# Delta rule attention: another order of the next unit's scaled keys, compact copies, value products and inverse products

### Which function is being tuned?

```python
def _L3_attn_ref(hidden_states, w_qkvz, w_ba, conv_w, A_log, dt_bias, norm_weight, w_out):
    import jax, jax.numpy as jnp
    import numpy as np
    from jax import lax
    B, S, HID = (4, 256, 256)
    NH, DK, DV = (32, 64, 64)
    KDIM, VDIM = (NH * DK, NH * DV)
    CONV_DIM = 2 * KDIM + VDIM
    K_CONV = 4
    EPS = 1e-06

    def _l2norm(x):
        return x * lax.rsqrt(jnp.sum(x * x, -1, keepdims=True) + EPS)
    Bsz, Sl, _ = hidden_states.shape
    qkvz = (hidden_states @ w_qkvz.T).reshape(Bsz, Sl, NH, 2 * DK + 2 * DV)
    q, k, v, z = jnp.split(qkvz, [DK, 2 * DK, 2 * DK + DV], axis=-1)
    ba = (hidden_states @ w_ba.T).reshape(Bsz, Sl, NH, 2)
    b, a = (ba[..., 0], ba[..., 1])
    mixed = jnp.concatenate([q.reshape(Bsz, Sl, -1), k.reshape(Bsz, Sl, -1), v.reshape(Bsz, Sl, -1)], -1)
    mixed = jnp.swapaxes(mixed, 1, 2)
    mixed = lax.conv_general_dilated(mixed, conv_w, (1,), [(K_CONV - 1, 0)], dimension_numbers=('NCH', 'OIH', 'NCH'), feature_group_count=CONV_DIM)
    mixed = jnp.swapaxes(mixed, 1, 2)
    qf, kf, vf = jnp.split(mixed, [KDIM, 2 * KDIM], axis=-1)
    q = qf.reshape(Bsz, Sl, NH, DK)
    k = kf.reshape(Bsz, Sl, NH, DK)
    v = vf.reshape(Bsz, Sl, NH, DV)
    g = -jnp.exp(A_log) * jax.nn.softplus(a + dt_bias)
    beta = jax.nn.sigmoid(b)
    q = _l2norm(q) * DK ** (-0.5)
    k = _l2norm(k)
    qs = jnp.moveaxis(q, 1, 0)
    ks_ = jnp.moveaxis(k, 1, 0)
    vs = jnp.moveaxis(v, 1, 0)
    gs = jnp.moveaxis(g, 1, 0)
    bs = jnp.moveaxis(beta, 1, 0)

    def step(Sstate, xs):
        q_t, k_t, v_t, g_t, b_t = xs
        Sstate = Sstate * jnp.exp(g_t)[..., None, None]
        kv = jnp.einsum('bhk,bhkv->bhv', k_t, Sstate)
        delta = (v_t - kv) * b_t[..., None]
        Sstate = Sstate + k_t[..., :, None] * delta[..., None, :]
        o_t = jnp.einsum('bhk,bhkv->bhv', q_t, Sstate)
        return (Sstate, o_t)
    S0 = jnp.zeros((Bsz, NH, DK, DV), q.dtype)
    _, o = lax.scan(step, S0, (qs, ks_, vs, gs, bs))
    o = jnp.moveaxis(o, 0, 1)
    var = jnp.mean(o * o, -1, keepdims=True)
    o = o * lax.rsqrt(var + EPS) * norm_weight * jax.nn.sigmoid(z)
    return o.reshape(Bsz, Sl, VDIM) @ w_out.T
```

### What does the change do?

The scaled copies of the keys move: the copy for the values (into vk) is made first and in two halves, one from each bank, beside the squares of the keys, which are taken in two halves too; the copy into ka stays behind the sum of squares. TensorE does the second value product ahead of the second key product. ScalarE makes the compact copies of nT (into y) before it copies mT, the outputs of t are copied in two pieces around the squares of the keys, and GpSimd makes its quarter of y before it gates the outputs. VectorE convolves f's last kind between the two decayed halves, and turns the diagonals before the first state. The inverse's products, from inverse_y to inverse_above, stand one slot later, turn_values too; the four output projections get other banks and slots. The diff, without the names of the semaphores and what stands in start and end:

```diff
--- before.py
+++ after.py
...
-        POUT = (B3 + 1, A3, A3, B3)
+        POUT = (B3 + 1, B3 + 1, A3, A3)
...
-            def solve(f, t=None):
+            def last_quarter(f, t=None):
+
+                n = f[0]
+                pool.wait_ge(sqa, 2 * t[0] + 2) if t else pool.wait_ge(db_d, 2 * n + 2)
+                pool.wait_ge(nt_d, 2 * n + 2)
+                pool.tensor_tensor(y[quarter(3), :, :], nT[quarter(3), :, side(3)], one(3), ALU.mult).then_inc(nc3_d, 1)
+                pool.wait_ge(nc3_d, n + 1)
+
+            def solve(f):
 
                 n = f[0]
                 c = Chain(pool, sub, SUBS * n)
                 eye = ct[:, EYE3]
-                pool.wait_ge(rz, 2 * t[0] + 2) if t else pool.wait_ge(db_d, 2 * n + 2)
-                pool.wait_ge(nt_d, 2 * n + 2)
-                pool.tensor_tensor(y[quarter(3), :, :], nT[quarter(3), :, side(3)], one(3), ALU.mult).then_inc(nc3_d, 1)
-                pool.wait_ge(nc3_d, n + 1)
                 pool.wait_ge(eg_p, 2 * n + 2)
                 c.link(pool.tensor_tensor(xb, eye, eye, ALU.mult))
                 pool.wait_ge(nd_d, n + 1)
...
@@ -2408,9 +2413,12 @@
                     scaled(f)
                 if t:
                     squares(t)
+                if f:
+                    last_quarter(f, t)
+                if t:
                     gated(t)
                 if f:
-                    solve(f, t)
+                    solve(f)
                     sided(f)
                 if p:
...
-                if t:
-                    hold(xa, 4 * n)
                 if f:
                     hold(ev, 6 * f[0] + 6)
                     hold(x_d, 2 * n + 2)
                     turn_keys(f)
                     hold(y4_d, 2 * n + 2)
+                    if t:
+                        hold(xa, 4 * n)
                     decay(f)
                 hold(xtx, 4 * n + 4)
                 hold(xt_d, 2 * n + 2)
@@ -2645,12 +2653,12 @@
                     hold(cv_d, 9 * f[0] + 6)
                     hold(dec_d, 2 * f[0] + 2)
                     key_products(f, 0)
-                if f:
-                    hold(k_ev, f[0] + 1)
-                    key_products(f, 1)
                 if t:
                     hold(sqo_d, 2 * n)
                 values_and_keys(1)
+                if f:
+                    hold(k_ev, 3 * f[0] + 3)
+                    key_products(f, 1)
                 key_sums(0)
                 key_sums(1)
...
-                    if c == 8 and f:
+                    if c == 8 and t:
+                        pe.wait_ge(xa, 4 * n + 1)
+                        project_out(t, 1)
+                    if c == 9 and f:
                         hold(ev, 6 * p[0] + 4) if p else hold(lnd, 2 * t[0] + 2)
                         turn_values(f)
-                    if c == 9 and f:
+                    if c == 10 and f:
                         if p:
-                            pe.wait_ge(xa, 4 * n + 1) if t else pe.wait_ge(ev, 6 * p[0] + 2)
+                            pe.wait_ge(xa, 4 * n + 2) if t else pe.wait_ge(ev, 6 * p[0] + 2)
                         hold(zv, 2 * n + 2)
                         inverse_y(f, (lambda k: project(p, 4, k)) if p else None)
-                    if c == 10 and t:
+                    if c == 11 and t:
                         pe.wait_ge(v_ev, f[0] + 1) if f else pe.wait_ge(lnd, 2 * t[0] + 2)
-                        project_out(t, 1)
-                    if c == 11 and f:
+                        project_out(t, 2)
+                    if c == 12 and f:
                         hold(v_ev, f[0] + 1)
-                        hold(ev, 6 * p[0] + 5) if p else hold(xa, 4 * n + 1)
+                        hold(ev, 6 * p[0] + 5) if p else hold(xa, 4 * n + 2)
                         inverse_z(f, (lambda k: project(p, 5, k)) if p else None)
-                    if c == 12:
+                    if c == 13:
                         if t:
-                            pe.wait_ge(xa, 4 * n + 2)
+                            pe.wait_ge(xa, 4 * n + 3)
                         if f:
-                            inverse_zt(f, (lambda k: out_part(t, 2, k)) if t else None)
+                            inverse_zt(f, (lambda k: out_part(t, 3, 0) if k == 0 else None) if t else None)
                         elif t:
-                            project_out(t, 2)
-                    if c == 13:
+                            out_part(t, 3, 0)
+                    if c == 14:
                         if f:
                             inverse_below(f)
                         if t:
-                            pe.wait_ge(ev, 6 * p[0] + 6) if p else pe.wait_ge(zv, 2 * n + 2)
-                            project_out(t, 3)
-                    if c == 14 and f:
+                            out_part(t, 3, 1)
+                    if c == 15 and f:
                         inverse_above(f)
...
             def key_squares(f):
                 n = f[0]
-                act.wait_ge(trk, n + 1)
-                act.activation(flat(ksq[:]), ps[:, B3:B3 + 2, :].rearrange("p a n -> p (a n)"), ACT.Square).then_inc(ksq_d, 1)
+                for a in range(2):
+                    act.wait_ge(k_ev, 3 * n + 1) if a else act.wait_ge(trk, n + 1)
+                    act.activation(flat(ksq[:])[:, half(a)], ps[:, B3 + a, :], ACT.Square).then_inc(ksq_d, 1)
...
+                if t:
+                    outputs(t, 0)
                 if f:
                     key_squares(f)
+                if t:
+                    outputs(t, 1)
+                if f:
                     decays(f)
-                if t:
-                    outputs(t)
                 parts(0)
                 parts(1)
                 if f:
+                    compacted(f)
                     act.wait_ge(sse_d, f[0] + 1)
                 for g in range(2):
                     act.wait_ge(wk, 2 * n + g + 1)
                     act.activation(parted(mT[:, grp(g), :]), wide(UW[g])[:, :, :, 0, :], ACT.Copy).then_inc(mt_d, 1)
                 if f:
-                    compacted(f)
                     decays_upto(f)
...
-            def outputs(t):
+            def outputs(t, a):
 
                 n = t[0]
                 chunks = lambda v, a: v.rearrange("p (j a n) -> p a j n", a=2, n=CH3)[:, a]
-                for a in range(2):
-                    act.wait_ge(o_p, NC3 * n + NC3)
-                    src = ps[:, C3 + a, :].rearrange("p (j n) -> p j n", n=CH3)
-                    act.activation(chunks(o[:], a), src, ACT.Copy).then_inc(o_d, 1)
-                    act.activation(chunks(sqo, a), src, ACT.Square).then_inc(sqo_d, 1)
+                act.wait_ge(o_p, NC3 * n + NC3)
+                src = ps[:, C3 + a, :].rearrange("p (j n) -> p j n", n=CH3)
+                act.activation(chunks(o[:], a), src, ACT.Copy).then_inc(o_d, 1)
+                act.activation(chunks(sqo, a), src, ACT.Square).then_inc(sqo_d, 1)
...
-                dve.wait_ge(ksq_d, n + 1)
+                for a in (1, 0):
+                    dve.wait_ge(trk, n + 1) if a else dve.wait_ge(ksq_d, 2 * n + 1)
+                    dve.tensor_tensor(parted(vk[:, b, :, 1, :])[:, a], turned(B3)[:, a], by_parity(scal(eg, pr, b))[:, a], ALU.mult).then_inc(k_ev, 1)
+                dve.wait_ge(ksq_d, 2 * n + 2)
                 c.link(dve.tensor_reduce(each(ssr[:]), flat(ksq[:]).rearrange("p (a j n) -> p a j n", a=2, n=HALF), AX.X, ALU.add))
...
-                dve.tensor_tensor(parted(ka[b][:, :, 0, :]), turned(B3), by_parity(kds[:]), ALU.mult).then_inc(kd_d, 1)
-                dve.tensor_tensor(parted(vk[:, b, :, 1, :]), turned(B3), by_parity(scal(eg, pr, b)), ALU.mult).then_inc(k_ev, 1)
+                dve.tensor_tensor(parted(ka[b][:, :, 0, :]), turned(B3), by_parity(kds[:]), ALU.mult).then_inc(k_ev, 1)
...
                 if f:
-                    convolve(f, 6)
                     keys(f)
                     decayed(f, 0)
                     decayed_pairs(f, 0)
+                    convolve(f, 6)
                     decayed(f, 1)
                     decayed_pairs(f, 1)
                 for g in range(2):
                     dve.wait_ge(mt_d, 2 * n + g + 1)
                     dve.wait_ge(qe_d, 2 * n + g + 1)
                     dve.tensor_tensor(parted(pT[:, grp(g), :]), wide(UW[g])[:, :, :, 1, :], parted(qe[b][:, grp(g), :]), ALU.add).then_inc(pt_d, 1)
+                if f:
+                    diagonals(f)
+                    gather(f)
                 for q in range(NC3 - 1):
                     dve.wait_ge(s_p, (NC3 - 1) * n + q + 1)
                     if q == 0:
@@ -3132,39 +3151,34 @@
                         last = dve.scalar_tensor_tensor(out=st[:, q + 1, :], in0=st[:, q, :], scalar=scal(gcs, pr, b)[:, q:q + 1],
                                                         in1=ps[:, D3 + q % 2, 0:HALF], op0=ALU.mult, op1=ALU.add)
                     last.then_inc(s_d, 1)
-                    if f and q == 0:
-                        diagonals(f)
-                        gather(f)
```

(47 more changed lines are left out.)

### What did one profiled run look like?

One profiled execution on the slowest core, in us unless ns is written; L12 is line 12 of the kernel. 1 busy time (PEld: TensorE's weight loads), 2 busy tenths in 40 slices (PEclk: granted clock), 3 DMA queues, 4 the chain that ended last, 5 costly groups with the idle time before them and its releaser, 6 DMA issues. The chain is left out here.

```text
span 4963.5 us, 109754 instructions
## 1 busy us (share of the span) xinstructions
PE 4176.8 (84%) x45077; PEld 2501.2 (50%) x45136; DVE 2315.9 (47%) x3897; ACT 1697.6 (34%) x2637; POOL 1268.4 (26%) x1757
## 2 busy tenths in 40 slices
PE   7789759999975876778899779889888888888869
PEld 3333645445533643445655455555555555555546
DVE  5942244334443233341233256666666666666641
ACT  2057121221221112323111245555445554555432
POOL 2000110000005041230000044445544445455412
PEclk8689669999986995888899779999999999999979
DMA  1000000000002430000100000000000000000000
GB/s 44 1 1 1 27 33 0 10 10 0 3 29 86 139 96 22 0 1 22 52 0 1 10 5 9 9 8 9 9 8 8 9 8 8 8 8 8 5 15 18
DMA packets 37945, 91.88 MB, mean 19 GB/s; under 512 B 6992, under 2 KB 27251, under 8 KB 33998
## 3 DMA queue, kind: packets, MB, share of 16 engines
q1 hardware_dynamic: 27150, 69.45, 4.1%
q0 software_dynamic: 6144, 11.62, 0.8%
q10 hardware_dynamic: 4224, 4.19, 0.3%
HBM read 69.96 MB, written 20.45 MB: 18 GB/s over the span
## 5 line engine op out<-in xcount | busy, mean ns | idle before, releaser
L2457 PE MATMUL ps<-h_normT,h_w 128*128 128x512 f32 (+1 forms) x1008 | 473.5, 578 | 45.3 <-DVE h_xx L3057 35.0
L2993 DVE SCALAR_TENSOR_TENSOR h_cv<-h_raw,h_cw,h_cv 128x1023 f32<-128x1023 f32 (+2 forms) x288 | 371.4, 1299 | 21.3 <-ACT h_cv L2825 19.3
L3132 DVE SCALAR_TENSOR_TENSOR h_st<-h_st,d_gcs,ps 128x64 f32<-128x64 f32 x448 | 124.4, 278 | 486.7 <-PE ps L2752 486.2
L2824 ACT ACTIVATE h_raw<-ps 128x512 f32<-128x512 f32 x192 | 114.1, 594 | 494.0 <-PE ps L2457 493.2
L877 PE MATMUL ps<-a_probT,a_v 128*128 128x512 f32 x512 | 233.4, 616 | 25.1 <-DVE a_probT L939 25.1
L2358 POOL TENSOR_TENSOR h_gm<-h_gm,h_tmp 128x15 f32<-128x15 f32 (+7 forms) x480 | 240.7, 501 | 37.6
L2457 PEld LDWEIGHTS ps<-h_normT,h_w 128*128 128x128 f32 x1008 | 179.4, 210 | 140.2 <-issue 120.7
L854 PE MATMUL ps<-a_qkT 128*128 128x512 f32 x512 | 230.0, 593 | 3.1 <-DVE a_v L930 3.1
L2357 POOL TENSOR_TENSOR h_tmp<-h_gm 128x15 f32<-128x15 f32 (+7 forms) x480 | 203.4, 424 | 96.3 <-DVE h_gm L3044 61.2
L2752 PEld LDWEIGHTS ps<-h_st,h_mT 64*64 64x64 f32 x1792 | 94.5, 138 | 238.4 <-issue 231.1
L1922 PE MATMUL ps<-h_normT,e_wgu 128*128 128x512 f32 (+1 forms) x448 | 202.8, 596 | 4.9 <-DMA e_wd<-in_e_wd 3.7
(11 more groups left out here) (524 smaller groups left out, 9401.5 us busy)
## 6 DMA issues: line engine op xcount, KB each, us to landing
m_wgu<-in_m_wgu SPq DMA_DIRECT2D x8, 1408.0 KB
h_w<-in_d_w SPq DMA_DIRECT2D x48, 128.0 KB
m_wd<-in_m_wd SPq DMA_DIRECT2D x8, 704.0 KB
m_rows_in<-r_zero SPq DMA_DIRECT2D x4, 1024.0 KB
e_xe<-m_rows_in SPq DMA_DIRECT2D x8, 512.0 KB
m_rows_out<-e_y ACTq DMA_DIRECT2D x8, 512.0 KB
e_wgu<-in_e_wgu SPq DMA_DIRECT2D x1, 3520.0 KB
a_t_raw<-in_t_w SPq DMA_DIRECT2D x4, 768.0 KB, 4.3
```

What stands on the lines that cost most here:

```text
L2457: last = pe.matmul(ps[:, PROJ[m], lo:hi], w[:, kind, k, :], hT[:, k, b * S + tb * BANK + lo:b * S + tb * BANK + hi], start=(k == 0), stop= ...
L2993: dve.scalar_tensor_tensor(out=d, in0=raw[:, kind, 0:S - back], scalar=tap(pr, kind, TAPS3 - 1 - back), in1=d, op0=ALU.mult, op1=ALU.add). ...
```

### How fast was the old version?

| what | value |
|---|---|
| median of 3 runs | 4942.72 us |
| the profiled execution's own time | 4965.2 us |
| its span | 4963.5 us |
| PE busy | 4176.8 us (84%) |
| PEld busy | 2501.2 us (50%) |
| DVE busy | 2315.9 us (47%) |
| ACT busy | 1697.6 us (34%) |
| POOL busy | 1268.4 us (26%) |
| granted TensorE clock, mean | 0.885 |

### What happened to the run time?

The edit saved 1.6% of the run time.

The changed kernel takes 4864.55 us, the median of 4 runs (4861.90 to 4866.78), against 4940.58 us of the kernel before (4 runs, 4927.69 to 4958.38): ratio 0.9843, 95% interval 0.9812 to 0.9875. The profiled execution took 4866.78 us, 98.4 us less than the profiled one of before, so the two traces differ by more than the medians do.

A forecast was written before the change was run, and what follows sets the result against it. TensorE, hardly ever idle, was taken as the bound. 4.1 + 0.9 - 1.5 - 0.7 = 2.8 us per unit, 87 us over 31 units, took 4943 to 4856, said as 4860 us; range 4800 to 4925 us.

The forecast's parts named there:

- That closes the pause, and I take the 4.1 us as gained.: Ahead of second key product: value product and one copy fewer end TensorE's wait for scaled keys, gaining 4.1 us per unit.
- A new pause ahead of the states, 1.5 us of the gain.: Ahead of the states: ScalarE's compact copies and the second half of nT make TensorE wait, costing 1.5 us per unit.
- case for the other side: Pause moves ahead of states, exceeds 4 us, slows matmuls: 1 us more per unit, 4975 us; over 1% slower 0.07.
- The inverse product waits for its transposes ... that goes too: Inverse product's wait for transposes, in five of eleven units, vanishes by one later slot: 0.9 us per unit gained.
- The end of the unit, 0.7 us.: Before the decays, the unit's end waits for VectorE's last copies and last addition: costs 0.7 us per unit.

### Why was the prediction right on the time and off in its terms?

The forecast was 4860 us and 4864.55 us was measured. That they lie so close is luck, since the traces do not bear out the sum behind it: 2.8 us per unit, 87 us over 31 units, where they show 49.6 to 56.7 us in 31 periods of the delta rule's loop, 1.6 to 1.8 us each, and 6 us behind them. The rest of the 76 us between the medians lies ahead of the loop, in stages that nobody changed; in three traces, two of the same kernel before and one of the changed, the loop began at 2853.1, 2820.3 and 2810.5 us. Why it began earlier was not sought.

**The main cause.** The changed kernel wins mostly because TensorE runs the same 33,088 matmuls of the loop at a higher granted clock, 0.95 for 0.92: they are busy for 1565.6 us and not 1607.2. Its idle time there falls by 8 us only (211.5 to 203.5). The Trainium skill, "TensorE: Matmul & The Clock Gate", Part 1, lists two states of the clock, 1.2 and 2.4 GHz; the trace agrees, since it grants 1.00 or 0.50 (0.50 from 3716.5 to 3722.5 us of the kernel before, for one) and the means of 0.92 and 0.56 are mixtures of time at either.

In the kernel before, the lower level stood in the second half of the states, behind one of two pauses that alternate from unit to unit. Where TensorE's loop does not turn, TensorE waited 1.9 us for the transposed blocks of the inverse, and the lower level followed in 13 of 14 units, for 92 us in all. Where the loop turns, it stalled twice with little work between, and the lower level followed in 13 of 13 units, for 99 us in all; in one of them two stalls of 1.5 us were followed by 11.7 us at a granted clock of 0.56, with 1.22 us for a projection half that takes 0.70 at the full clock. Each half of the change removed one of the two. With the new order of keys, copies and value products alone, the wait for the transposes fell to 0.4 us and none of the 14 units had the lower level behind it, while all 13 with a turn kept it. With the later slots of the inverse's products and the new slots of the output projections alone, that wait stayed at 1.8 us (4 of 14 units), and none of the 13 with a turn had the lower level. With both, 14 us of these 190 us are left. The new pause ahead of the states takes part of it back: 68 us at the lower level lie behind it, where 4 lay before.

That the work between the stalls keeps the clock up is not shown. With the compact copies put back, the slots are those of the change, and yet 9 of the 13 units with a turn had the lower level, while waits of 2.1 us for the transposes were followed by it in 3 of 14 units only. Why the clock fell behind some pauses and not behind others of the same length stays open.

**"That closes the pause, and I take the 4.1 us as gained."** The step missed in its size. The wait of the second key product for the scaled keys did vanish (57.3 us in 26 units before, no such wait in the list after). With the second value product put back behind it, a wait of 0.96 us per unit returned and the loop took 46.2 us more than without that edit, so the order was needed and not the earlier copy alone. But 1.7 of the 4.1 us were slow matmuls read from a single unit, and that unit was one of the slow ones: from its decay product to its first state it took 15.6 us, as five of thirty took over 15 and most 12.9 or 13.8. Over thirty units the key side has a granted clock of 0.97, which costs some 0.4 us (13.6 us x 0.03), not 1.7. The true gain is shown by the kernel with the compact copies put back, in which the pause was closed and hardly any other opened: its key side takes 10.9 us on average against 13.6 and 13.9 in two traces of the kernel before, some 2.8 us.

**"A new pause ahead of the states, 1.5 us of the gain."** Right in mechanism and too small in size. TensorE waits 2.1 us per unit ahead of the first state for pT, a sum that VectorE forms behind ScalarE's copy of mT, and by the 68 us at the lower level behind it, less the 4 of before, the slow matmuls cost some 1.2 us per unit more (64 / 2 / 27, an estimate). The prediction named such slow matmuls, but only in its case for the other side. With ScalarE's compact copies put back behind the copies of mT, and VectorE's turned diagonals behind the first state, that wait fell from 56.7 to 8.6 us and the loop got 53.5 us shorter, 1.7 us per unit; the kernel took 4822.72 us. The chain was named rightly for the side on which I lost, as convolution, second half of nT, compact copies, mT, pT; but the convolution was charged nothing in the sum. With it alone put back ahead of the keys the kernel took 4820.23 us. By the medians each of the two moves costs 42 to 44 us of what the change could have brought.

**"The inverse product waits for its transposes ... that goes too", 0.9 us.** This step failed in its mechanism and in its price. I laid it to the later slot. With the slots alone changed the wait stayed (30.4 us in all against 28.8 before); with the rest of the change alone it fell to 8.9 us; with the compact copies and the diagonals put back it rose again to 34.3 us. So what shortens it is that the compact copies and the diagonals come earlier; which of the two was not told apart. And the lower clock behind that wait and behind the loop's turn was charged nothing, though it is the larger part: 190 us at the lower level before and 14 after in 27 units, some 3.3 us per unit (176 / 2 / 27, an estimate).

**The end of the unit, 0.7 us.** The stretch from the turned keys to the decay product grew by 0.44 us on average (1.43 to 1.87 us). In the last 6 us of a unit TensorE's idle time grew by 0.46 us (0.78 to 1.24), and the lower clock there took about as much again, so the price is some 0.9 us.

**The terms do not add.** With the new order of keys, copies and value products alone the kernel took 4875.07 us, with the slots alone 4862.78 us, with both 4864.55 us. A sum of terms per unit could not see this. On top of the first half, the slots take away 7.6 us of busy time in the loop (1573.2 to 1565.6) but add 12.3 us of idle time (191.2 to 203.5). The new waits there are those of the states for VectorE's running state: 17.6 us in 28 waits, against 1.3 us in 3 with the first half alone.

### What carries over to other kernels?

When a reordering fills a wait, follow the engine that now finishes later, and charge every operation that was moved into its chain: here a 1.9 us copy and a 1.3 us convolution, both harmless where they stood, gave back 42 to 44 us each. Price slow matmuls from the mean over the loop and not from the unit in view, and look for them behind every pause that a change moves or fills. Compare busy time of equal work first: here it changed by 41.6 us with the same 33,088 matmuls, so most of the gain came through the clock and not through the waits. Test each half of a change alone: the wait that I laid to the later slots was shortened by the other half. Take a second trace of the kernel before when two spans differ by more than the medians.

### What did the runs show of the hardware?

- The granted clock can fall behind short stalls, and for longer than they last. Around 3711 us in the kernel before, TensorE was busy for 5.83 of 9.00 us and kept a granted clock of 1.00; in the 11.7 us behind that it had 0.56, though busy for 11.44 us. Behind a single wait of 1.91 us it had 0.55 for 11.5 us. Behind the turn of the loop the lower level followed in 13 of 13 units before and in 3 of 13 after the change.
- The stalls with no releaser come in every second unit, where TensorE's loop turns (1.5 to 2.0 us in the kernel before). The Trainium skill, "Runtime: NRT & Kernel Launch", section "Instruction fetch mechanics", says that a taken branch whose target isn't held must fetch it first. That agrees with the place and the alternation; no run here took the branch away.
- VectorE's convolution of 1023 columns took 1.28 us alone, and 2.15 us where GpSimd added its squares beside it. In the loop its mean rose from 1.30 to 1.44 us with the change. The Trainium skill, "GPSIMD Engine Reference", section 1, names contention of GpSimd with VectorE instructions that have two SBUF inputs; this agrees.
- One stretch beside a scatter, from the first to the last of 96 matmuls of one product with 48 of another between them, took 109.2 us in one execution and 65.5 us in another of the same kernel, with 13 matmuls that began 2.8 us behind the one before in the slow one. The cause was not sought.
